# Loading weight tiles in pairs: 2 MB transfers with rows of 16384 bytes in a transformer block on eight cores

## The edit

The weights are laid out in device memory by pairs of tiles: for each of the 128 partitions the 8192 bytes of the even tile are followed by the 8192 bytes of the odd one. Tiles 10 to 53 are loaded two at a time, in 22 transfers of 2 MB with rows of 16384 bytes, into two neighbouring slots of the ring. Such a transfer waits until both slots are free, and both tiles count as landed when the whole transfer has. Tiles 0 to 9 and 54 to 57 are loaded as before, from rows that now lie 16384 bytes apart. The ring keeps its 10 slots.

```diff
+PAIRED = range(RAW, TILES - 4)
...
+        def whole_landed(t):
+
+            slot = t % RAW
+            if t in PAIRED:
+                return landed[slot - slot % 2], 16 * (t // RAW + 1)
+            return landed[slot], 16 * sum(n % RAW == slot and (n not in PAIRED or n % 2 == 0) for n in range(t + 1))
+
...
-            def load(t):
+            def wait_free(t):
+
                 if t - RAW in NATIVE:
 
                     sp.wait_ge(used, t - RAW + 1)
                 elif t >= RAW:
 
                     sp.wait_ge(ready, pieces_before(t - RAW + 1))
-                if transfers(t) > 1:
+
+            def load(t):
+                wait_free(t)
+                tile = weights[t // 2, :, t % 2]
+                if t in PAIRED:
+
+                    if t % 2 == 0:
+                        wait_free(t + 1)
+                        sp.dma_start(raw[:, t % RAW:t % RAW + 2], weights[t // 2]).then_inc(landed[t % RAW], 16)
+                elif transfers(t) > 1:
                     for n in range(pieces(t)):
                         part = piece(t, n)
-                        sp.dma_start(raw[:, t % RAW, part], weights[t, :, part]).then_inc(piece_landed[t, n], 16)
+                        sp.dma_start(raw[:, t % RAW, part], tile[:, part]).then_inc(piece_landed[t, n], 16)
                 else:
-                    sp.dma_start(raw[:, t % RAW], weights[t]).then_inc(landed[t % RAW], 16)
+                    sp.dma_start(raw[:, t % RAW], tile).then_inc(landed[t % RAW], 16)
...
             def round_tile(t):
                 if transfers(t) == 1:
-                    act.wait_ge(landed[t % RAW], 16 * (t // RAW + 1))
+                    act.wait_ge(*whole_landed(t))
...
                 if t in NATIVE:
                     if blk == 0:
-                        pe.wait_ge(landed[t % RAW], 16 * (t // RAW + 1))
+                        pe.wait_ge(*whole_landed(t))
...
+    weights = weights.reshape(-1, 2, P, BLOCKS, COLS).transpose(0, 2, 1, 3, 4)
```

More of the change, by code:

```diff
@@ L1015 @@
     ins = [{"in_x": np.ascontiguousarray(tokens[c]), "in_ctxT": np.ascontiguousarray(context[c]),
-            "in_weights": weights, "in_biases": biases} for c in range(CORES)]
+            "in_weights": np.ascontiguousarray(weights), "in_biases": biases} for c in range(CORES)]
     nc = bacc.Bacc("TRN2", target_bir_lowering=False, num_devices=1, dynamic_dma_scratch_size=1024)
```

## The computation

```python
# x: (16, 64, 1024), ctx_512: (16, 1601, 256), all float32
x = x + cross_attention(layernorm(x), ctx_512)   # 16 heads of 64, causal mask, Wq, Wkv_expand (2048 x 256), Wout
x = x + self_attention(layernorm(x))             # 64-element heads, x @ Wq + bq and so on, scores / 4, @ Wo + bo
h = layernorm(x).astype(float16).astype(float32)
h = gelu(h @ W0.T + bias0).astype(float16)       # W0: 4096 x 1024
x = x + (h.astype(float32) @ W1.T + bias1).astype(float16)   # W1: 1024 x 4096
```

## Where the time went without the edit

| | |
|---|---|
| time before, median of 3 runs | 199.4 us (198.43 to 210.12) |
| profiled execution: its own time | 197.32 us |
| profiled execution: span of the slowest core | 195.6 us (all cores 193.6 to 195.6) |
| TensorE busy | 173.8 us (89%) |
| VectorE busy | 150.8 us (77%) |
| ScalarE busy | 130.0 us (66%) |
| weight queue, share of 16 DMA engines | 94.9%, 62.08 MB |
| weight tiles of 1024 KB: transfers, median from issue to landing | 55, 18.3 us |
| mean granted TensorE clock | 0.999 to 1.000 |

### Profiler output for the unedited kernel

How to read it: one execution, slowest core, us unless ns; L and a number is a source line. 1 busy time by engine, 2 the same in 40 slices (tenths; PEclk the granted TensorE clock), 3 DMA queues, 4 the chain that set the end, 5 groups by cost and what they waited for, 6 DMA issues and landing times.

```text
span 195.6 us, 2485 instructions; the slowest of 8 cores (193.6 to 195.6 us)
## 1 busy us (share of the span) xinstructions
PE 173.8 (89%) x990; PEld 126.3 (65%) x990; DVE 150.8 (77%) x124; ACT 130.0 (66%) x120; POOL 7.9 (4%) x18
## 2 busy tenths in 40 slices
PE   0389999999999999999999999999999997566991
PEld 0334476655877887877778877776677765444640
DVE  1470457589589997798998789999899867686793
ACT  2222653499663779587388678989899774748391
POOL 3630000000010000000000010000000000000000
PEclk9999999999999999999999999999999999999999
DMA  6899999999999999999999999999999999999923
GB/s 184 258 325 328 337 367 323 357 325 347 354 345 333 347 355 333 345 343 332 320 318 322 343 350 328 343 337 352 342 345 335 338 355 337 357 309 276 274 96 107
DMA packets 10117, 62.22 MB, mean 318 GB/s; under 512 B 1129, under 2 KB 1513, under 8 KB 3067
## 3 DMA queue, kind: packets, MB, share of 16 engines
q1 hardware_dynamic: 10107, 62.08, 94.9%
HBM read 61.55 MB, written 0.52 MB: 317 GB/s over the span
## 4 chain that ended last, share of the span: by engine, by line
PE 34%; issue 30%; DMA 18%; DVE 11%; ACT 4%; SPq 0%; POOLq 0%; POOL 0%; DVEq 0%
PE accs L690 26%; DMA raw<-in_weights 18%; DVE w_lo L507 8%; PE bank_s L690 5%; ACT w_hi L336 3%; PE bank_t L792 1%; DVE stats L526 1%; DVE res L524 1%; PE accs L815 1%; PE accs L709 1%; DVE halfs L534 1%; PE bank_t L956 0%; PE bank_s L780 0%; PE bank_t L764 0%; ACT flat L358 0%
## 5 line engine op out<-in xcount | busy, mean ns | idle before, releaser
L507 DVE TENSOR_TENSOR w_lo<-raw,w_hi 128x2048 fp32r<-128x2048 f32 (+2 forms) x58 | 116.1, 2031 | 20.6 <-ACT w_hi L336 20.5
L336 ACT ACTIVATE w_hi<-raw 128x2048 fp32r<-128x2048 f32 (+2 forms) x58 | 98.8, 1710 | 24.4 <-DMA raw<-in_weights 17.6
L690 PE MATMUL accs<-w_hi,xT_hi 128*128 128x512 f32 x116 | 46.8, 403 | 0.6 <-DVE w_lo L507 0.6
L690 PE MATMUL accs<-w_lo,xT_hi 128*128 128x512 f32 x116 | 45.3, 391 | 0.0
L690 PE MATMUL bank_s<-w_hi,acts 128*128 128x512 f32 x64 | 26.7, 417 | 7.2 <-DVE w_lo L507 7.1
L690 PE MATMUL accs<-w_hi,acts 128*128 128x512 f32 x104 | 31.0, 397 | 0.0
L690 PEld LDWEIGHTS accs<-w_hi,xT_hi 128*128 128x128 f32 x116 | 21.8, 188 | 6.5 <-issue 1.7
L690 PE MATMUL bank_s<-w_lo,acts 128*128 128x512 f32 x64 | 25.0, 391 | 0.0
L690 PEld LDWEIGHTS accs<-w_lo,xT_hi 128*128 128x128 f32 x116 | 21.8, 188 | 4.2
L690 PEld LDWEIGHTS accs<-w_hi,acts 128*128 128x128 f32 x104 | 19.4, 188 | 4.5 <-issue 0.2
L690 PEld LDWEIGHTS bank_s<-w_hi,acts 128*128 128x128 f32 x64 | 12.0, 187 | 15.2 <-DVE w_lo L507 7.8
(11 more groups left out here) (73 smaller groups left out, 134.2 us busy)
## 6 DMA issues: line engine op xcount, KB each, us to landing
raw<-in_weights SPq DMA_DIRECT2D x55, 1024.0 KB, 18.3
raw<-in_weights SPq DMA_DIRECT2D x8, 256.0 KB, 22.1
raw<-in_weights SPq DMA_DIRECT2D x2, 512.0 KB, 25.9
res<-in_x SPq DMA_DIRECT2D x1, 512.0 KB, 3.5
out<-res SPq DMA_DIRECT2D x1, 256.0 KB, 2.4
out<-res SPq DMA_DIRECT2D x2, 128.0 KB, 2.3
ctx_T<-in_ctxT SPq DMA_DIRECT2D x1, 128.0 KB, 3.3
late<-in_biases SPq DMA_DIRECT2D x1, 72.0 KB
```

What stands on the lines that cost most here:

```text
L336: nc.scalar.activation(w_hi[:, slot, part], raw[:, t % RAW, part], ACT.Copy).then_inc(hi_done, 1)
L507: nc.vector.tensor_tensor(w_lo[:, slot, part], raw[:, t % RAW, part], w_hi[:, slot, part].bitcast(F32), ALU.subtract).then_inc(ready, 1)
L690: last = nc.tensor.matmul(bank, tokens, w, start=start and n == 0, stop=stop and n == len(passes) - 1)
```

## Timing with the edit

Slower: a run takes 2.7% more time than it did.

The change made the kernel slower: 1.0272 times the time before, with a 95% interval of 1.0212 to 1.0331, so about 203.2 us where the kernel before takes 198.1 us. (The median of all six runs, 210.68 us, is no measure of it: in four of them the cores of one or both dies ran at a lower clock, and the ratio leaves those out.) The profiled execution took 203.21 us with a span of 201.7 us on core 3; its cores lie between 197.5 and 201.7 us.

The account below looks back on a forecast made before the run. The prediction took the kernel to be bound by its weight stream from 10 to 178 us. It summed 199.4 - 1.3 (longer rows) + 0.3 (left at the end) = 198.4 us, range 194.4 to 201.8.

Parts of the forecast that it names:

- The kernel is bound by its weight stream from 10 to 178 us: From 10 to 178 us DMA engines are busy nearly throughout, at 342 to 344 GB/s in the two middle stretches.
- Longer rows might be worth up to 5.1 us, counted as 1.3: Weight stream: halving the rows for 44 of 58 tiles saves at most 5.1 us; a quarter counted, minus 1.3 us.
- the 28 ns a row: Weight loads: fixed time per row, estimated from 117 ns for 2048 bytes and 383 ns for 8192.
- The doubt that the shared memory holds the stream: Weight stream: eight cores stream at once and their shared memory may already limit them, where longer rows give nothing.
- A transfer is 18.8 us in flight, so the queue should not run dry: Weight queue: median flight of 18.8 us, some six tiles, should keep the queue filled despite loading by pairs.
- the waits for free slots hide behind the transfers in flight: Weight ring: waiting until two slots are free was to stay hidden behind the queue; no time was added.
- The first tile of a pair comes 3.07 us late only in the last stage, where it matters: Last stage: both tiles land together, so the first of a pair comes 3.07 us late.
- Behind the last pair 0.3 us is left: End: after tile 53 VectorE is 2.29 us behind, regains about 0.8 us per single tile; perhaps 0.3 us remains.
- The way to slower: Where TensorE frees slots, pairs wait for the later one; queue dry 5 us, 204 us; over 2% slower given 0.12.

## Looking back

### Why the prediction was wrong

**Main cause.** A pair of tiles counts as landed only when both have, and the engines behind it work in program order, one tile at a time: the kernel took 1.0272 times the time before, about 203.2 us, where 198.4 us was forecast. With the same layout and the same wait for two free slots, but a landing for each tile, the kernel took 0.9993 of the time before. With two short transfers and a joint landing it took 1.0187 times the time before, beside 5 to 6 us more on 197.26 us for the changed kernel in the same session. These two were measured in different sessions, the first with a stream of 333 to 335 GB/s (the slower stream) and the second with 341 to 344 (the fuller one); the kernel with separate landings was not run at the fuller stream, nor the changed kernel at the slower one. What the 2 MB transfer adds to the joint landing is open; the two kernels differed by up to about 2 us in that session, within the noise of so few runs.

**The loss has two parts.** In the changed kernel's trace the weight stream of the slowest core took 4.5 us more and the work behind its last piece 1.4 us more, of 6.1 us in all. On the two cores whose stream was least delayed (178.9 and 178.1 us, where both had 177.8) the spans still grew by 3.1 and 5.3 us, 1.5 and 4.1 of them behind the last piece.

- *The stream.* ScalarE rounds tile 10 ahead of a copy that TensorE needs for the attention, and tile 14 ahead of the copies of the normalized tokens. The late landings moved that last copy from 57.17 to 61.42 us. TensorE sat idle for 2.51 us, and its granted clock then stood at 0.50 of 2.4 GHz in 62 to 66 us. The tokens of the second normalization were copied at 122.12 us instead of 115.26 us. VectorE normalizes before it frees the next slots, so the loads were issued late, and in 110 to 140 us the DMA engines were busy for 0.81 of the time instead of 1.00: 5.7 us in which the bound stream stood still. (It lost 4.5 in the end, partly since in 178 to 182 us it moved 344 GB/s, where the kernel before moved 270.) The wait for two slots has a share in it: SyncE's pause between two requests was 8.35 us before and 10.56 us after, because the next one had to wait for the second slot, 2.2 us more. By itself that was not enough. With two short transfers landing jointly every core had a pause of 10.2 us, and the four cores that copied those tokens by 118.0 us kept a share of 0.99 to 1.00; the four that copied them at 119.2 to 120.8 us had 0.91 to 0.97. In the changed kernel the cores came at 118.1 to 122.1 us, with 0.96 down to 0.81. So an emptied queue goes with the lateness. Whether the lateness would empty it with single slots at the fuller stream was not run; at the slower stream, with tiles 10 to 15 alone in pairs, it did not (copied at 118.9 to 121.6 us, a pause of 8.35 us, a share of 1.00, 1.0025 times the time before).
- *The work behind the last pair.* When tiles 52 and 53 had landed, VectorE had six tiles to do and worked 13.79 us without a gap. With tiles 44 to 57 single the time from the last piece to the last store fell back to 5.4 us (7.5 us in the changed kernel beside it), but the kernel still took 1.0160 times the time before: at the fuller stream this is the smaller part, by the slowest core and by this kernel. At the slower stream it was the larger: pairs from tile 16 on only, with a punctual TensorE and a full queue, cost 1.26% (0.44 to 2.08), and that time was 8.8 us against 5.9 with separate landings.

The Trainium skill (TensorE: Matmul & The Clock Gate, Part 1, "What's actually happening") tells of a gate that passes either the full or half the clock according to recent activity; the trace agrees, with granted clocks of 1.00 before the idle 2.51 us and 0.50 after them.

**Point by point.**

- *The kernel is bound by its weight stream from 10 to 178 us.* Right, and this is why the idle 5.7 us were not made up.
- *Longer rows might be worth up to 5.1 us, counted as 1.3.* The mechanism did not show. (The rates used give 4.9 us, not 5.1.) In 50 to 90 us the slowest core's stream moved 341 and 344 GB/s with rows of 16384 bytes and 342 and 344 with 8192, so the 28 ns a row, worked out from a tail stretch at 281 GB/s, was no cost of a row there. One stretch did gain: in 90 to 110 us the mean of the cores was 340 GB/s instead of 320, worth about 1.1 us (an estimate, 20 GB/s over 20 us at 344 GB/s). That this is near 1.3 us is luck, as a cost of each row would show in every stretch. The doubt that the shared memory holds the stream fits 50 to 90 us; no run tests it. The Trainium skill (HBM Reference, "Specifications (TRN2)") gives about 358 GB/s for a core whose neighbour also streams; the measured 344 lies below it in both kernels.
- *A transfer is 18.8 us in flight, so the queue should not run dry.* This is the step that failed, and with it that the waits for free slots hide behind the transfers in flight: the queue stood idle for 5.7 us. The median hid the stretch at 110 to 140 us, where the shortest flight was 11.4 us before and 9.6 us after, and where a pause of 8.35 us in the requests grew to 10.56. The slack of a ring has to be read where it is smallest, and with TensorE late, not from the median over the kernel.
- *The first tile of a pair comes 3.07 us late only in the last stage, where it matters.* Failed as well: lateness met ScalarE at 46 and 59 us too, ahead of copies that TensorE waited for. Tile 14 had landed at 53.99 us before and counted as landed at 59.58 us after, 5.6 us later; 3.0 of them are the way to tile 15 (56.99 us before), the rest a stream that ran behind by then and a long transfer whose 16 parts ended 5.1 us apart. The only slack was the 1.25 us that ScalarE had waited for the turned tokens, so the copy slipped by 4.25 us.
- *Behind the last pair 0.3 us is left.* Mis-sized; the tail grew by 1.4 us on the slowest core. The sum left out ScalarE's rounding ahead of VectorE's. From the landing of the last pair it is 1.96 + 13.79 = 15.75 us to the end of VectorE's work, while the last piece lands 12.68 us after the pair, so VectorE ends 3.1 us behind the last piece; in the kernel before it ended 1.4 us behind it. That leaves 1.7 us, not 0.3.
- *The way to slower: pairs wait for the later of two slots where TensorE frees them, the queue runs dry for 5 us, 204 us.* Near in size (5.7 us idle, about 203.2 us) and half right in kind. The wait for the later slot is in the trace, 2.2 us, but at slots that VectorE frees, and it emptied the queue only on cores that the joint landing had made late, which this way left out.

### What to carry to other kernels

A larger transfer delays its first part until its last part has landed. Before merging loads, look at each in-order engine for the item it takes next behind that first part, and price the delay there as well as at the end of the stream. A request for two slots also leaves only when the second is free, so look at the longest pause in which no slot comes free: it grows by the work on one item. If the stream is saturated already, compare its rate in saturated stretches to see whether rows can bring anything at all; if two tiles share a request, give each its own completion.

### What the runs showed of the hardware

- Rows of 16384 and of 8192 bytes moved the same 341 to 345 GB/s at the fuller stream (mean of the eight cores in 50 to 62 and in 70 to 90 us). One stretch differed: in 90 to 110 us the mean of the eight cores was 320 GB/s in the kernel before and 323 in the one with short transfers landing jointly, but 340 in the changed kernel, both times, and 341 with pairs up to tile 43. Why is open; at the slower stream the kernel with separate landings moved 333 there.
- The same kernel before took 197.3 us in one session and 201.6 to 201.7 us in two others, and the streams of the variants differed likewise, 341 to 344 against 331 to 337 GB/s. The place where the pairs cost time moved with it: an idle queue in the middle at the fuller stream, the work behind the last pair at the slower one.
- An idle stretch of 2.51 us on TensorE was followed by a granted clock of 0.50 for about 6 us on core 3, while cores 5 and 6 in the same execution kept 1.00 after 1.62 and 1.91 us, their copies 1.3 us earlier. The order is not strict: core 1 was idle for 1.76 us and had 0.74 in 62 to 66 us.
